# One fp32 transformer layer: the first block of x in four chunks, the other blocks split at other places in the order, and 48 constant products at the head of TensorE's program

**Trace summary.** How to read it: one execution, slowest core, us unless ns; L and a number is a source line. 1 busy time by engine, 2 the same in 40 slices (tenths; PEclk the granted TensorE clock), 3 DMA queues, 4 the chain that set the end, 5 groups by cost and what they waited for, 6 DMA issues and landing times.

```text
span 1925.4 us, 33285 instructions
## 1 busy us (share of the span) xinstructions
PE 1862.7 (97%) x9090; PEld 1535.3 (80%) x9090; DVE 1573.2 (82%) x2831; ACT 1206.3 (63%) x2381; POOL 983.5 (51%) x907
## 2 busy tenths in 40 slices
PE   7999999999999999999999999999986699999998
PEld 5888888888888888888888888878875588888886
DVE  4889899899999998989899999989898566645554
ACT  4777777777777777777777777777776112222221
POOL 1566565666666666656566666666656222211110
PEclk9999999999999999999999999999999799999999
DMA  4012021111110111101111111011131555401100
GB/s 131 23 39 50 23 50 28 46 39 45 34 50 23 51 34 39 50 23 51 28 45 35 50 34 46 28 50 27 30 99 60 181 199 188 142 28 44 44 22 23
DMA packets 103000, 107.58 MB, mean 56 GB/s; under 512 B 16561, under 2 KB 73905, under 8 KB 100785
## 3 DMA queue, kind: packets, MB, share of 16 engines
q1 hardware_dynamic: 99824, 100.59, 17.5%
q0 software_dynamic: 1280, 4.20, 0.6%
q10 hardware_dynamic: 1728, 0.79, 0.2%
HBM read 80.25 MB, written 25.30 MB: 55 GB/s over the span
## 4 chain that ended last, share of the span: by engine, by line
PE 91%; DVE 4%; issue 2%; DMA 2%; ACT 1%; POOL 0%; SPq 0%; ACTq 0%; DVEq 0%; POOLq 0%
PE bank L783 9%; PE bank L785 9%; PE bank L784 9%; PE bank L849 7%; PE bank L815 6%; PE bank L816 6%; PE bank L814 6%; PE bank L851 6%; PE bank L850 6%; PE bank L1414 3%; PE bank L1415 3%; PE bank L1154 3%; PE bank L1155 3%; PE bank L1156 3%; PE bank L1398 3%; PE bank L1399 3%
## 5 line engine op out<-in xcount | busy, mean ns | idle before, releaser
L527 POOL TENSOR_TENSOR lo_odd<-p_odd,p_hi 128x512 fp32r<-128x512 f32 (+1 forms) x352 | 394.8, 1133 | 298.2 <-DVE bank L724 117.8
L527 POOL TENSOR_TENSOR lo_even<-p_even,p_hi 128x512 fp32r<-128x512 f32 (+3 forms) x288 | 325.6, 1141 | 229.0 <-ACT p_hi L543 91.0
L783 PE MATMUL bank<-x_hi,w_hi 128*128 128x512 f32 x768 | 321.7, 419 | 13.2 <-DVE x_lo L638 9.7
L694 DVE TENSOR_TENSOR top<-bank,top 128x512 f32<-128x512 f32 (+2 forms) x528 | 308.8, 585 | 10.1 <-ACT p_odd L543 5.1
L785 PE MATMUL bank<-x_hi,w_lo 128*128 128x512 f32 x768 | 303.2, 395 | 0.0
L784 PE MATMUL bank<-x_lo,w_hi 128*128 128x512 f32 x768 | 302.7, 394 | 0.0
L849 PE MATMUL bank<-p_hi,v_hi 128*128 128x512 f32 (+3 forms) x640 | 250.0, 391 | 7.5 <-POOL lo_odd L527 3.3
L851 PE MATMUL bank<-p_hi,v_lo 128*128 128x512 f32 (+3 forms) x640 | 233.9, 366 | 0.0
L815 PE MATMUL bank<-q_lo,k_hi 128*128 128x512 f32 (+3 forms) x640 | 233.1, 364 | 0.0
L814 PE MATMUL bank<-q_hi,k_hi 128*128 128x512 f32 (+3 forms) x640 | 232.5, 363 | 0.6 <-DVE top L694 0.6
L816 PE MATMUL bank<-q_hi,k_lo 128*128 128x512 f32 (+3 forms) x640 | 233.0, 364 | 0.0
(11 more groups left out here) (122 smaller groups left out, 3983.7 us busy)
## 6 DMA issues: line engine op xcount, KB each, us to landing
rinv_all<-rinv_scratch SPq DMA_DIRECT2D x64, 256.0 KB, 3.9
z_scratch<-z_raw SPq DMA_DIRECT2D x64, 256.0 KB, 2.3
zt_raw<-z_scratch SPq DMA_DIRECT2D x16, 1024.0 KB, 4.8
x_raw<-in_xT SPq DMA_DIRECT2D x4, 1024.0 KB, 6.8
f_raw<-in_w SPq DMA_DIRECT2D x16, 256.0 KB, 4.4
f_raw<-in_w2T SPq DMA_DIRECT2D x16, 256.0 KB, 2.5
wo_raw<-in_wo SPq DMA_DIRECT2D x8, 512.0 KB, 3.3
x_t<-in_x SPq DMA_DIRECT2D x16, 256.0 KB, 4.9
```

What stands on the lines that cost most here:

```text
L527: pool.tensor_tensor(slot(s, n, True)[:, 0:w], slot(s, n)[:, 0:w], p_hi[:, n % PRING, 0:w].bitcast(F32), ALU.subtract).then_inc(lo_done, 1)
L783: nc.tensor.matmul(out[:], w_hi[:, col, c, :], x_hi[:, c, blk], start=(c == 0), stop=False)
```

**Timings so far.**

| | before |
|---|---|
| median of three runs | 1927.23 us |
| profiled execution, its own time | 1927.07 us |
| span of its trace | 1925.4 us |
| PE busy | 1862.7 us (97%) |
| DVE busy | 1573.2 us (82%) |
| ACT busy | 1206.3 us (63%) |
| POOL busy | 983.5 us (51%) |
| share of PE in the chain that ended last | 91% |
| PE's first product starts | 9.71 us |

**Task.**

```python
q = einsum('bpd,hde->bphe', x, W_Q) + b_Q          # k and v alike
scores = einsum('bqhe,bkhe->bhqk', q, k) / sqrt(128)
attn = softmax(where(causal, scores, -1e5))
z = einsum('bkhe,bhqk->bqhe', v, attn)
x = layernorm(x + einsum('bqhe,hed->bqd', z, W_O) + b_O)
h = gelu(x @ absmean_quant(w1).T + b1)              # quantized to -1, 0, 1
x = layernorm(x + h @ absmean_quant(w2).T + b2)
```

**Patch.** The load of block 0 is four transfers of one row c each, with a semaphore of its own each; ScalarE and VectorE split it in four instructions each in place of two, and unit q0 waits for each c alone. The split of block 1 goes from before the list to position 3.9, that of block 2 from 3.0 to 8.0, that of block 3 from 8.0 to 13.0. TensorE runs 48 bf16 products of the identity with itself (128 x 128 by 128 columns) into the bank `z_ps` as soon as the constants are there. The numbers waited for on `x_lo_ready` follow.

```diff
@@ -38,6 +38,7 @@
 SBANKS = 3
 SLOTS = 27
 PRING = 4
+WARM = 48
 UNITS = ("q0", "k0", "q1", "k1", "q2", "k2", "q3", "v0", "v1", "k3", "v2", "v3")
 STEP = NT / len(UNITS)
 S_AT, LAG, LEAD = 9.75, 25.0, 4.25
@@ -175,7 +176,7 @@
 
 def first_frame():
 
-    return frame(True, False, [(3.0, ("x", 2)), (8.0, ("x", 3))])
+    return frame(True, False, [(3.9, ("x", 1)), (8.0, ("x", 2)), (13.0, ("x", 3))])
 
 
 def last_frame(heads, parts):
@@ -308,6 +309,7 @@
     shift, acc, z_ps = banks[5], banks[6], banks[7]
 
     x_loaded = [sem(f"x_loaded{g}") for g in range(GROUPS)]
+    x_first = [sem(f"x_first{c}") for c in range(C)]
     x_hi_ready = sem("x_hi_ready")
     x_lo_ready = sem("x_lo_ready")
     consts = sem("consts")
@@ -406,7 +408,9 @@
 
     def sync(sp, wo_load, zt_load):
 
-        for g in range(GROUPS):
+        for c in range(C):
+            sp.dma_start(x_raw[:, 0, c, :], xT[c * P:(c + 1) * P, 0:BANK]).then_inc(x_first[c], 16)
+        for g in range(1, GROUPS):
             blk = slice(g * BANK, (g + 1) * BANK)
             if g == 1:
 
@@ -449,7 +453,7 @@
                 elif kind == "f_load":
                     if frame_head.reg is None and frame_head.add == 0 and n == 0:
 
-                        sp.wait_ge(x_lo_ready, GROUPS + 1)
+                        sp.wait_ge(x_lo_ready, C + GROUPS - 1)
 
                     head.wait(sp, f_summed, 2, n)
                     sp.dma_start(f_raw[:], f_v[n][head.index(), :, :]).then_inc(f_loaded, 16)
@@ -549,14 +553,14 @@
             if n == 0:
                 act.dma_start(b_raw[:, 0:3], bqkv[0, :, :]).then_inc(b_loaded, 16)
 
-        def x_part(g, cs=slice(0, C)):
+        def x_part(g):
             blk = slice(g * BANK, (g + 1) * BANK)
             act.wait_ge(x_loaded[g], 16)
-            hi_part(x_hi[:, cs, blk], x_raw[:, g, cs, :]).then_inc(x_hi_ready, 1)
-
-        for c in (0, 2):
-            x_part(0, slice(c, c + 2))
-        x_part(1)
+            hi_part(x_hi[:, :, blk], x_raw[:, g, :, :]).then_inc(x_hi_ready, 1)
+
+        for c in range(C):
+            act.wait_ge(x_first[c], 16)
+            hi_part(x_hi[:, c, 0:BANK], x_raw[:, 0, c, :]).then_inc(x_hi_ready, 1)
         act.wait_ge(b_set, 3)
 
         def run(frame_head, items):
@@ -601,7 +605,7 @@
                     head.wait(act, pv_done, NT, n + 1 - user_before(slot_ring, head.parity, n))
                     if frame_head.reg is None and frame_head.add == 0 and slot_ring[at] >= EVEN:
 
-                        act.wait_ge(x_lo_ready, (slot_ring[at] - EVEN) // 4 + 2)
+                        act.wait_ge(x_lo_ready, (slot_ring[at] - EVEN) // 4 + C)
                     hi_part(slot(head.parity, n)[:, 0:w], score[bank_ring[at]][:, 0:w]).then_inc(copied, 1)
                 elif kind == "exp":
                     w, s = width(n), slot(head.parity, n)
@@ -631,21 +635,23 @@
         for_heads(act, run)
 
     def vector(dve, wo_lo_part, zt_lo_part):
-        def x_part(g, cs=slice(0, C)):
+        def x_part(g):
             blk = slice(g * BANK, (g + 1) * BANK)
 
-            dve.wait_ge(x_hi_ready, g + 2 if g else cs.start // 2 + 1)
-            dve.tensor_tensor(x_lo[:, cs, blk], x_raw[:, g, cs, :], x_hi[:, cs, blk].bitcast(F32),
-                              ALU.subtract).then_inc(x_lo_ready, 1)
+            dve.wait_ge(x_hi_ready, C + g)
+            dve.tensor_tensor(x_lo[:, :, blk], x_raw[:, g, :, :], x_hi[:, :, blk].bitcast(F32), ALU.subtract
+                              ).then_inc(x_lo_ready, 1)
 
         dve.wait_ge(w_loaded[0], 16)
         dve.tensor_copy(w_hi[:, 0, :, :], w_raw[:, 0, :, :]).then_inc(w_part[0], 1)
         dve.wait_ge(w_part[0], 1)
         dve.tensor_tensor(w_lo[:, 0, :, :], w_raw[:, 0, :, :], w_hi[:, 0, :, :].bitcast(F32), ALU.subtract
                           ).then_inc(w_ready[0], 1)
-        for c in (0, 2):
-            x_part(0, slice(c, c + 2))
-        x_part(1)
+        for c in range(C):
+
+            dve.wait_ge(x_hi_ready, c + 1)
+            dve.tensor_tensor(x_lo[:, c, 0:BANK], x_raw[:, 0, c, :], x_hi[:, c, 0:BANK].bitcast(F32), ALU.subtract
+                              ).then_inc(x_lo_ready, 1)
         dve.wait_ge(b_set, 3)
 
         def run(frame_head, items):
@@ -762,6 +768,9 @@
     def tensor(pe, fill):
         pe.wait_ge(consts, 9)
 
+        for n in range(WARM):
+            nc.tensor.matmul(z_ps[:, 0:P], ident_bf[:], ident_bf[:], start=True, stop=True)
+
         def run(frame_head, items):
             for d, it in items:
                 head, kind, n = frame_head.back(d), it[0], it[1] if len(it) > 1 else 0
@@ -776,10 +785,10 @@
                             head.wait(pe, w_ready[col], 1, 1)
                         if frame_head.reg is None and frame_head.add == 0 and col == 0:
 
-                            pe.wait_ge(x_lo_ready, g + 2 if g else 1)
+                            pe.wait_ge(x_lo_ready, C + g if g else 1)
                         ring_free(pe, head, ("unit", n))
-                    if frame_head.reg is None and frame_head.add == 0 and n == 0 and c == 2:
-                        pe.wait_ge(x_lo_ready, 2)
+                    if frame_head.reg is None and frame_head.add == 0 and n == 0 and c:
+                        pe.wait_ge(x_lo_ready, c + 1)
                     nc.tensor.matmul(out[:], w_hi[:, col, c, :], x_hi[:, c, blk], start=(c == 0), stop=False)
                     nc.tensor.matmul(out[:], w_hi[:, col, c, :], x_lo[:, c, blk], start=False, stop=False)
                     last = nc.tensor.matmul(out[:], w_lo[:, col, c, :], x_hi[:, c, blk], start=False,
```

**Outcome.** The kernel needs nearly the same time, 0.17% less.

The changed kernel takes 1923.56 us (median of 20 runs, 1921.72 to 1925.91), the kernel before 1927.05 us (20 runs beside them, 1925.83 to 1927.65). The ratio is 0.9983, with an interval of 0.9977 to 0.9990: 3.5 us less by the medians, 1.9 to 4.4 us by the interval.

A forecast was written before the change was run, and what follows sets the result against it. TensorE was taken to bound the kernel, the change acting on its waits at the start: 3.6 us from q1's earlier start plus 1.65 from the clock, some 5.2, less 0.5 for block 3; 1927.2 - 4.7 = 1922.5 us, range 1920.6 to 1924.8.

The forecast's parts named there:

- the band that had 0.27: Whole kernel: a time within 0.2% of the kernel before, given a chance of 0.27.
- q0's parts no longer wait for the splits of blocks 1 and 2: Start, ahead of q1: x_lo of block 1 ends last, ready at 17.5 us; q1 starts about 17.55, 3.6 us earlier.
- the clock stays at 2.4 GHz over a gap of some 2.5 us: Between k0 and q1: PE idles less than the 3.5 us of before, the clock holds, saving another 1.65 us in q1.
- worth nothing directly: At q0: chunks and 48 products shorten q0 by some 2 us, but only lengthen the wait for block 1.
- The forecast's own 17.5 us: Ahead of q1: x_lo of block 1 ready at 17.5 us, from arrival at 13.27 and 1.91 and 2.29 us of splitting.
- block 3's split among the score tiles costs 0.5 us: Among the score tiles: 1.9 us on ACT, then 2.3 on DVE, three score banks to cover it; 0.5 us taken off.
- the head start lasts to the end: Behind block 3's split: PE is full, so the head start should last to the end, 4.7 us.
- the clock's 1.65 us: In q1: the saving expected from the clock staying at 2.4 GHz after the gap, 1.65 us.
- The strongest way to no gain: Block 3's split and a clock falling in the gap cost PE everything, chunked transfers delaying block 1; about 1927.5 us.

**Why the time came out near the forecast, and where its steps missed.**

The forecast was 1922.5 us, 4.7 less than before, with a range of 1920.6 to 1924.8. Measured were 1923.56 and 3.5 less (ratio 0.9983, 0.9977 to 0.9990). The more likely outcome was held to be a gain of over 0.2% (0.70); by the ratio it is 0.17%, in the band that had 0.27, and the interval reaches into both.

The main cause of the gain: VectorE made q0's low part only after it had split blocks 1 and 2 of x, and TensorE stood idle for it from the end of k0 to 21.17 us. In the new order nothing but block 1 is waited for, and q1, the third projection unit, starts at 17.11 us. With the order put back and the rest of the change kept, the gain is gone (ratio 1.0000, 0.9991 to 1.0009), and q1 starts at 21.20 us. With the new order but without the 48 products it is all there (0.9979).

- That q0's parts no longer wait for the splits of blocks 1 and 2, and q1 then starts at 17.55 us, 3.6 us earlier: right. In the profiled execution it started at 17.11, 4.06 earlier, as the split of block 1 could begin 0.46 us sooner than the 13.27 us that was counted. That was luck: in the five other kernels that load block 0 in four pieces it began between 13.18 and 13.78.
- That the clock stays at 2.4 GHz over a gap of some 2.5 us, because the gap is shorter than the 3.5 of before, another 1.65 us: this step failed. The gap was 2.50 us as forecast, but from 17.7 us on the granted clock was 0.50, the 1.2 GHz level, and q1 took 4.44 us where 2.7 was counted. The term measured zero. It fell as well after gaps of 2.24 us (the new order alone), 2.74 (no products) and 2.85 (58 products at the head). The price itself was sized well: in two kernels with ten products of 128 x 512 laid into the gap ahead of q1, which left 1.5 and 1.7 us of it, q1 ran at granted clock 1.00 and took 2.89 and 2.86 us. The Trainium skill, page "TensorE: Matmul & The Clock Gate", Part 1, says that the throttled level is the default and that activity releases it. The traces agree in that q1 went at 0.43 us a product after the idle time and at 0.23 again before it ended. They also show that the level fell late: in the changed kernel some 0.6 us after the products had begun again.
- That the four pieces of block 0 and the 48 products are "worth nothing directly": half wrong. It holds for the products, for without them the ratio is 0.9979 against 0.9983. It doesn't hold for the pieces. ScalarE makes q0's high part ahead of block 1's, so block 1 can be split only when q0 has ended. With the order alone q0 ended near 14.8 us, block 1's split began at 15.36 instead of 12.81, and q1 at 19.65 instead of 17.11. That kernel took 1926.44 us (ratio 0.9991, 0.9982 to 1.0000), and in the same group of runs the one with the order and the pieces, without the products, took 1923.92: 2.5 us of the gain hang on the pieces. The forecast's own 17.5 us took the early end of q0 for granted without saying so.
- That block 3's split among the score tiles costs 0.5 us: right, and 0.3 us in size. The head start went from 4.03 us at the first score tile to 3.72 behind it. With the old order and the rest of the change kept, nothing is lost between these two places.
- That the head start lasts to the end: it did for the most part. In the profiled execution it was 3.72 us at 34 us, 3.39 at 1072, 2.57 at 1252 and 2.8 at the end. 0.67 us of the loss is a stall of TensorE at 1242.8 us for which no engine is named. The same stall (0.56 us, at 1242.0) stood in the trace of the kernel that had 38 of the products at the head and ten larger ones in the gap ahead of q1, but not in that with 48 at the head and the old order, whose program for TensorE is as long. The three kernels without added products and the two with 58 don't have it either. Its cause wasn't tried.

The time thus came out close in part by luck: a start 0.46 us earlier and a smaller price of block 3 made up for a part of the clock's 1.65 us. Without that term the forecast would have been 1924.2 us, also inside its range, so the range says nothing for the step on the clock.

The changed kernel spreads over 4.2 us in 20 runs, and the one before over 1.8 beside them. That isn't shown to come from the change: in another group the kernel before spread over 3.8 us in 33 runs. Between 1440 and 1530 us, where TensorE is only two thirds busy, the granted clock was 0.85 in the trace of the kernel before and 0.79 in that of the changed one; whether this is what varies from run to run stays open.

The strongest way to no gain was thought to be block 3's split and the fallen clock together, with block 1 delayed. The clock did fall, but that only left q1 as slow as before, and the rest did not come. The runs found another way that the prediction never named: TensorE's loop over pairs of heads. With ten constant products more at the head (58 for 48) TensorE stalled on each of the five returns of its loop, 0.5 to 1.1 us as idle time, and the kernel took 1.0005 of the time before: the whole gain gone, by products that are off the critical path themselves. In its trace the returns cost 4.4 us, and a later block 1 0.7 us ahead of the loop.

**What to carry to other kernels.**

In engines that execute in a fixed order, ask of each late operand what stands ahead of it in the queue, and then what the next one waits for: here the order freed q0's parts, but only the pieces of block 0 let the freed place be used. Products that keep TensorE busy bought nothing at the head of the program, ahead of a later wait. In the gap that ends at critical work ten of them took q1 from 4.44 us to 2.86; the whole kernel then took 0.9977 of the time before against 0.9983, which is within the intervals. Anything added to an engine's program ahead of a loop moves the loop: look at the first instruction of each trip for idle time without a releaser before judging what was added.

**What the runs showed of the hardware.**

The returns of TensorE's loop. Three kernels with no product added ahead of it (the one before among them) and three with 48 (the changed one among them) show no stall there. Both with 58 show five: 0.68 to 1.21 us of idle time each where ten of the 58 stood in the gap ahead of q1, 0.51 to 1.12 us where all stood at the head. The Trainium skill, page "Runtime: NRT & Kernel Launch", section "Instruction fetch mechanics", says that a taken branch to a place outside of what the sequencer holds must first fetch it. The place of the stalls and their having no releaser agree with that. By that rule it is where the target lies that counts, and here 20 instructions more than in the full change made the difference; which boundary they crossed, no run shows.

Two engines that slow each other. After the change, VectorE's subtraction of 128 x 512 took 1.64 us at 9.19 us, begun while GpSimd's own subtraction ran from 9.01 to 10.29. TensorE waited 0.83 us for that piece of x. At 7.75 us the same operation took 0.69 us, and it was GpSimd's rounding copy, begun at 7.82, that took 1.10 us, where it took 0.62 at 43.50 us. The timelines of DVE and of POOL after:

```profile
7.75 0.69 DVE L653 TENSOR_TENSOR x_lo<-x_raw,x_hi 128x512 fp32r<-128x512 f32 x1 [0.28 <-ACT x_hi L547]
9.19 1.64 DVE L653 TENSOR_TENSOR x_lo<-x_raw,x_hi 128x512 fp32r<-128x512 f32 x1 [0.75 <-ACT x_hi L547]
```

```profile
7.82 1.10 POOL L489 TENSOR_SCALAR w_hi<-w_raw 128x512 fp32r<-128x512 f32 x1 [0.30 <-DMA w_raw<-in_wk]
9.01 1.28 POOL L492 TENSOR_TENSOR w_lo<-w_raw,w_hi 128x512 fp32r<-128x512 f32 x1
```

In the kernel with 48 products at the head and ten in the gap the order of the two subtractions was the other way round, and so was the cost:

```profile
8.81 0.69 DVE L654 TENSOR_TENSOR x_lo<-x_raw,x_hi 128x512 fp32r<-128x512 f32 x1 [0.80 <-ACT x_hi L548]
8.93 1.72 POOL L493 TENSOR_TENSOR w_lo<-w_raw,w_hi 128x512 fp32r<-128x512 f32 x1
```

So in these pairs the one that began second was the slow one, and the first kept its time. No run took one of them away. In the changed kernel it cost nothing, as block 1 ended the wait behind it: in the other one q0 ended over 1 us sooner, and q1 started no earlier (17.51 us).
